# Offset convolution of two rows by four products instead of six, and the Gelu moved to the end of its slot

**Profile.** The page is one execution under the profiler, slowest core; times in us unless marked ns, Lnnn a source line. Parts: engine busy times, 40 slices in busy tenths (PEclk is TensorE's granted clock), DMA queues, the critical chain, the costliest instruction groups (busy, mean ns, idle before and its releaser), DMA issues.

```text
span 12497.8 us, 500766 instructions
## 1 busy us (share of the span) xinstructions
PE 10355.3 (83%) x187900; PEld 7789.2 (62%) x187900; DVE 7809.1 (62%) x11604; ACT 8591.7 (69%) x19604; POOL 6689.4 (54%) x6048
## 2 busy tenths in 40 slices
PE   3678888888888888888888888888888888882888
PEld 2346666666666666666666666666666666661667
DVE  6456667566666756666675665666576566751754
ACT  1347777777777777777777777777777777771777
POOL 0025555646555564655556465555656556566578
PEclk8779999999999999999999999999999999996999
DMA  4234444444444444444444444444444444441444
GB/s 136 57 77 117 116 116 117 113 117 114 116 118 116 115 112 118 113 114 116 114 113 118 117 114 115 115 116 111 117 117 113 117 116 114 114 115 40 112 122 117
DMA packets 1841852, 1394.44 MB, mean 112 GB/s; under 512 B 1036640, under 2 KB 1828960, under 8 KB 1836960
## 3 DMA queue, kind: packets, MB, share of 16 engines
q1 hardware_dynamic: 1834468, 1356.64, 42.6%
q0 software_dynamic: 4608, 2.37, 0.1%
HBM read 1182.07 MB, written 176.18 MB: 109 GB/s over the span
## 4 chain that ended last, share of the span: by engine, by line
PE 43%; DVE 13%; issue 12%; DVEq 9%; ACT 8%; SPq 5%; POOLq 4%; POOL 3%; DMA 2%; ACTq 1%
PE windows L1045 9%; PE bank_small L1003 6%; DVE bank_post L1557 6%; DVEq L1556 5%; PE bank_small L1059 5%; PE windows L1020 4%; DVE prod L1613 3%; PE bank_post L974 3%; PE bank_scores L920 2%; DVEq L1542 2%; POOLq L701 2%; ACT hats L1262 2%; PE bank_post L970 2%; PE bank_scores L929 1%; SPq L540 1%
## 5 line engine op out<-in xcount | busy, mean ns | idle before, releaser
L1613 DVE TENSOR_TENSOR prod<-windows,wy 128x640 f32<-128x640 f32 x4032 | 3289.4, 819 | 2718.5 <-PE windows L1020 2006.7
L700 POOL TENSOR_TENSOR prod<-prod 128x768 f32<-128x768 f32 x1344 | 2453.9, 1826 | 3956.6 <-DVE prod L1613 3954.8
L1045 PEld LDWEIGHTS windows<-fx,hats 64*56 64x56 f32 x129024 | 2574.8, 131 | 1406.5 <-issue 1310.7
L1045 PE MATMUL windows<-fx,hats 64*56 64x80 f32 x129024 | 3255.3, 240 | 191.0 <-issue 61.8
L1262 ACT ACTIVATE hats<-hats,cst 128x448 f32<-128x448 f32 x4032 | 2659.5, 660 | 345.4 <-DMA hats<-sample_columns 293.4
L1266 ACT ACTIVATE hats<-hats 128x448 f32<-128x448 f32 x4032 | 2293.6, 569 | 0.8
L1557 DVE SCALAR_TENSOR_TENSOR bank_post<-xpad,lepw,bank_post 128x448 f32<-128x448 f32 x2688 | 1850.1, 688 | 221.8 <-issue 0.4
L1003 PE MATMUL bank_small<-wom,ofp 128*128 128x216 f32 x8064 | 1757.3, 355 | 79.7 <-ACT rt L1316 77.2
L702 POOL TENSOR_TENSOR prod<-prod 128x384 f32<-128x384 f32 x1344 | 1495.7, 1113 | 192.9 <-issue 1.9
L705 POOL TENSOR_TENSOR val<-prod 128x384 f32<-128x384 f32 x1344 | 1437.7, 1070 | 268.6 <-issue 224.1
L1003 PEld LDWEIGHTS bank_small<-wom,ofp 128*128 128x128 f32 x8064 | 1437.1, 194 | 140.7 <-issue 101.9
(11 more groups left out here) (197 smaller groups left out, 12188.5 us busy)
## 6 DMA issues: line engine op xcount, KB each, us to landing
hats<-sample_columns SPq DMA_DIRECT2D x2688, 294.0 KB
ksel<-k_windows SPq DMA_DIRECT2D x3136, 32.0 KB
vsel<-v_windows SPq DMA_DIRECT2D x3136, 32.0 KB
fx<-map_columns SPq DMA_DIRECT2D x64, 420.0 KB
xpad<-in_x SPq DMA_DIRECT2D x17, 1568.0 KB, 11.1
q_windows<-qb SPq DMA_DIRECT2D x112, 224.0 KB, 2.8
k_windows<-kb SPq DMA_DIRECT2D x112, 224.0 KB, 3.3
v_windows<-vb SPq DMA_DIRECT2D x112, 224.0 KB, 3.2
```

What stands on the lines that cost most here:

```text
L700: pool.tensor_tensor(v[:, :, 0:n], v[:, :, 0:n], v[:, :, n:2 * n], ALU.add)
L1045: last[h] = pe.matmul(o[XP * part:XP * part + W], hat[:, W * part:W * (part + 1)], fx[XP * h:XP * h + XP, g, row:row + WR, :].rearrange("p ...
L1613: dve.tensor_tensor(o, x, w.unsqueeze(3).to_broadcast([128, 2, CP * WR, CG]), ALU.mult).then_inc(s_wm, 1)
```

**Timings so far.**

| | before |
|---|---|
| time, median of 3 (lowest to highest) | 12480.58 us (12480.57 to 12499.51) |
| profiled execution: time / span | 12499.66 / 12497.8 us |
| TensorE matmul busy | 10355.3 us (83%) |
| TensorE weight load busy | 7789.2 us (62%) |
| VectorE / ScalarE / GpSimd busy | 7809.1 / 8591.7 / 6689.4 us |
| chain that ended last | TensorE 43%, VectorE 13%, issue 12%, VectorE's queue 9%, ScalarE 8% |
| mean granted TensorE clock | 0.932 |

**Reference program.**

```
# layer 0: position conv, attention between chosen windows, and an MLP
x = x + dwconv3x3(x, pos_w, pos_b);  y = ln(x)
q, k, v = y @ qkv_w + qkv_b                     # 7 x 7 windows of 8 x 8 pixels
idx = top_k(mean(q) . mean(k), 4)               # 4 windows for each window
o = softmax(q k[idx]^T * scale) v[idx]          # 4 heads
x = x + (o + dwconv5x5(v, lepe_w)) @ wo
x = x + gelu(ln(x) @ mlp_w1 + b1) @ mlp_w2 + b2
# layer 1: deformable 3 x 3 convolution in 8 groups
feat_up = resize(feat_s)
arm = relu(conv1x1(x * (1 + gate(mean(x))), w_fsm))
off = relu(conv1x1(concat(arm, 2 * feat_up), w_off))
dy, dx, m = conv3x3(off, w_offmask) + b_offmask # 216 channels: the offset convolution
al = relu(deform_conv3x3(feat_up, dy, dx, sigmoid(m), w_dcn) + b_dcn)
out = al + x
```

**Change tried.** The four rows 4m to 4m+3 are now two tiles: the first has rows 4m and 4m+2, the second 4m+1 and 4m+3. GpSimd makes four combinations of padded feature rows (differences and a sum) for each block of four rows. Each is multiplied in three matmuls with a weight of its own, two of them combined once at the start. VectorE adds the four products up to the two tiles' offsets, in two reads and then four. Input rows and output are moved in blocks of four rows. The combined rows follow GpSimd's second group of row sums. The Gelu of step 7 runs at the end of ScalarE's slot, and the multiplication behind it is one slot later; the 25 taps of the 5 x 5 convolution are spread over 11 slots where there were 12.

```diff
+def first_row(t):
+    return 4 * (t // 2) + t % 2
+
+
+NBLK = NT // 2
+VCOMB = ((0, 2, ALU.subtract), (1, 3, ALU.subtract), (1, 2, ALU.add), (2, 1, ALU.subtract))
...
-LSL = BSL - 9
+LSL = BSL - 10
...
-            if 0 <= m < NB * BSL and m % BSL <= 9:
+            if 0 <= m < NB * BSL and m % BSL <= 10:
...
-            def load_tile(i, t):
+            def load_rows(i, m):
                 sp.wait_ge(s_xst, cnt(i, 16 * NB, 16 * NB))
                 hold(sp, "sp")
-                wait(sp, s_ost[t % 4], cnt(i, 16 * NT // 4, 16 * (t // 4)))
+                wait(sp, s_ost[m % 2], cnt(i, 16 * NBLK // 2, 16 * (m // 2)))
                 hold(sp, "sp")
-                sp.dma_start(xb[t % 4][:].rearrange("p h w -> p (h w)"),
-                             xdd[bass.ds(image(i), 1), :, 2 * t * W:2 * (t + 1) * W].rearrange("a p n -> p (a n)")
-                             ).then_inc(s_xl[t % 4], 16)
-
-            def store_tile(i, t):
-                sp.wait_ge(s_fin, cnt(i, NT, t + 1))
+                sp.dma_start(xb[m % 2][:].rearrange("p h w -> p (h w)"),
+                             xdd[bass.ds(image(i), 1), :, 4 * m * W:4 * (m + 1) * W].rearrange("a p n -> p (a n)")
+                             ).then_inc(s_xl[m % 2], 16)
...
+            def combine_rows(i, m, st):
+                pool.wait_ge(s_of, cnt(i, NB, combined_after(m) + 1))
+                wait(pool, s_om, cnt(i, 4 * NBLK, 4 * (m - 1) + st + 1))
+                a, b, op = VCOMB[st]
+                r = ofp[:, 0:PADR * XP].rearrange("p (r c) -> p r c", c=XP)
+                pool.tensor_tensor(vrows[:, st, 0:TP].rearrange("p (r c) -> p r c", c=XP),
+                                   r[:, 4 * m + a:4 * m + a + 3:2, :], r[:, 4 * m + b:4 * m + b + 3:2, :],
+                                   op).then_inc(s_vr, 1)
...
+                    if gi is not None and gt == 0:
+                        combine_rows(gi, 0, 0)
+                        combine_rows(gi, 0, 1)
                     if di is not None:
                         add_rows(di, t, 1)
+                    if ei is not None and et % 2 == 0 and et:
+                        combine_rows(ei, et // 2, 0)
+                        combine_rows(ei, et // 2, 1)
+                    if gi is not None and gt % 2 == 0:
+                        combine_rows(gi, gt // 2, 2)
+                        combine_rows(gi, gt // 2, 3)
...
-                elif k == 8:
+                elif k == 9:
...
-            def offsets(i, t, part):
-
-                if part == 0:
-                    pe.wait_ge(s_of, cnt(i, NB, min((2 * t + 2) // WS, NB - 1) + 1))
-
-                    wait(pe, s_fl, cnt(i, NT, t))
-                    wait(pe, s_rt, cnt(i, NT, t - 4))
-                for k in range(3 * part, 3 * part + 3):
-                    at = conv_rows(t)(k)
-                    mm = pe.matmul(bm[:, 0:3 * S], ofp[:, at:at + TP], wom[:, k, :], start=(k == 0), stop=(k == KK - 1))
-                if part == 2:
-                    mm.then_inc(s_om, 1)
+            def offsets(i, m, st):
+
+                bank = bs2 if m == 0 and st < 2 else bm
+                if st == 0 and m == 0:
+                    pe.wait_ge(s_os, cnt(i, P2, P2))
+                elif st % 2 == 0:
+                    wait(pe, s_fl, cnt(i, NT, 2 * m - 1 + st // 2))
+                    wait(pe, s_rt, cnt(i, NT, 2 * m - 5 + st // 2))
+                pe.wait_ge(s_vr, cnt(i, 4 * NBLK, 4 * m + st + 1))
+                for k in range(3):
+                    w = wg2[:, k, :] if st == 3 else wom[:, (0, 6, 3)[st] + k, :]
+                    mm = pe.matmul(bank[:, st % 2 * 216:st % 2 * 216 + 3 * S], vrows[:, st, k:k + TP], w,
+                                   start=(k == 0), stop=(k == 2))
+                mm.then_inc(s_om, 1)
 
             def turn_columns(i, t):
-                pe.wait_ge(s_pxy, cnt(i, NT, t + 1))
+                if t % 2 == 0:
+                    pe.wait_ge(s_pxy, cnt(i, NT, t + 2))
+                elif t < NT - 1:
+                    pe.wait_ge(s_oe, cnt(i, NBLK, t // 2 + 2))
                 pe.transpose(bm[0:S, 344:472], pxy[t % 4][:, S:2 * S], ident).then_inc(s_px, 1)
...
-                            row = 2 * t + k // 3 + part
+                            row = first_row(t) + k // 3 + 2 * part
...
-                        if fi is not None and q == OM:
-                            offsets(fi, ft, 2)
-                        if gi is not None and q >= Q - 2:
-                            offsets(gi, gt, q - Q + 2)
+                        if gi is not None and gt == 0 and q == 4:
+                            offsets(gi, 0, 0)
+                            offsets(gi, 0, 1)
+                        if ei is not None and et % 2 == 0 and et and q >= Q - 2:
+                            offsets(ei, et // 2, q - Q + 2)
+                        if gi is not None and gt % 2 == 0 and q >= Q - 2:
+                            offsets(gi, gt // 2, q - Q + 4)
...
-                elif k == 7:
-                    act.drain()
-                    act.activation(hid[:], hid[:], ACT.Gelu).then_inc(s_gl, 1)
-                    act.preload_act_table_set(exp_set)
+
+            def gelu(i):
+                act.drain()
+                act.activation(hid[:], hid[:], ACT.Gelu).then_inc(s_gl, 1)
+                act.preload_act_table_set(exp_set)
...
+                        if xi is not None and post_step(t * Q + q)[1] == 7:
+                            gelu(xi)
...
+            dve.tensor_tensor(wg2[:], wom[:, 0:3, :], wom[:, 6:9, :], ALU.add)
+            dve.drain()
+            dve.tensor_tensor(wom[:, 3:6, :], wom[:, 3:6, :], wg2[:], ALU.add)
+            dve.drain()
+            dve.scalar_tensor_tensor(out=wg2[:], in0=wg2[:], scalar=2.0, in1=wom[:, 3:6, :], op0=ALU.mult,
+                                     op1=ALU.subtract)
+            dve.drain()
+            dve.tensor_scalar(wg2[:], wg2[:], 0.5, None, ALU.mult)
+            dve.tensor_scalar(wom[:, 3:6, :], wom[:, 3:6, :], 0.5, None, ALU.mult)
...
-            def offsets(i, t):
-                dve.wait_ge(s_om, cnt(i, NT, t + 1))
-                wait(dve, s_vok, cnt(i, NT, t - 3))
-                dve.tensor_tensor(pxy[t % 4][:], bm[:, 0:3 * S], padd[:], ALU.add).then_inc(s_pxy, 1)
+            def offsets_outer(i, m):
+                bank = bs2 if m == 0 else bm
+                dve.wait_ge(s_om, cnt(i, 4 * NBLK, 4 * m + 2))
+                dve.tensor_tensor(upper[:], padd[:], bank[:, 0:3 * S], ALU.add)
+                dve.tensor_tensor(lower[:], padd[:], bank[:, 216:216 + 3 * S], ALU.subtract).then_inc(s_oe, 1)
+
+            def offsets_inner(i, m):
+                dve.wait_ge(s_om, cnt(i, 4 * NBLK, 4 * m + 4))
+                dve.tensor_tensor(upper[:], upper[:], bm[:, 0:3 * S], ALU.add)
+                dve.tensor_tensor(lower[:], lower[:], bm[:, 0:3 * S], ALU.add)
+                dve.drain()
+                wait(dve, s_vok, cnt(i, NT, 2 * m - 2))
+                dve.tensor_tensor(pxy[2 * m % 4][:], upper[:], bm[:, 216:216 + 3 * S], ALU.add)
+                dve.tensor_tensor(pxy[(2 * m + 1) % 4][:], lower[:], bm[:, 216:216 + 3 * S],
+                                  ALU.subtract).then_inc(s_pxy, 2)
...
-                        if fi is not None and q == OM + 1:
-                            offsets(fi, ft)
+                        if gi is not None and gt % 2 == 0 and q == (OM + 1 if gt else 5):
+                            offsets_outer(gi, gt // 2)
+                        if fi is not None and ft % 2 == 0 and q == OM + 1:
+                            offsets_inner(fi, ft // 2)
```

More of the change, by code:

```diff
@@ L65 @@
 P0 = A0 + BSL + 3
-G0 = P0 + 6 * BSL + 8
+G0 = P0 + 6 * BSL + 9
 O0 = (NT - 3) * Q
@@ L76 @@
 FXP = ((2, 16), (16, 31), (31, 45), (45, 60))
-FXT = tuple(-(-max(a - 7, 0) // 2) for a, _ in FXP)
-FXF = tuple((b - 1) // 2 + 1 for _, b in FXP)
-LSL = BSL - 9
+def first_row(t):
+    return 4 * (t // 2) + t % 2
+NBLK = NT // 2
+VCOMB = ((0, 2, ALU.subtract), (1, 3, ALU.subtract), (1, 2, ALU.add), (2, 1, ALU.subtract))
+FXT = tuple(min(t for t in range(NT) if first_row(t) + 8 >= min(a, 4 * NBLK + 5)) for a, _ in FXP)
+FXF = tuple(min([t for t in range(NT) if first_row(t) >= b] + [NT]) for _, b in FXP)
+LSL = BSL - 10
 SPARE = CP * WR * CG
@@ L135, in constants @@
     put("posadd", np.concatenate([dy, x[:, None] + (k % 3 - 1)[None], np.zeros((128, S))], 1))
-    put("kyrow", (k // 3 - 3)[None] + (half if SPLIT else 0 * half)[:, None])
+    put("kyrow", (k // 3 - 3)[None] + 2 * half[:, None])
     put("gidx", (PADR * G + g * PADR + 1)[None])
@@ L202, in build @@
         wom = sb("wom", [128, KK, 3 * S])
+        wg2 = sb("wg2", [128, 3, 3 * S])
         wdcn = sb("wdcn", [128, KK, C])
@@ L243, in build @@
         ofp = sb("ofp", [128, OFW])
+        vrows = sb("vrows", [128, 4, TP + 2])
+        upper = sb("upper", [128, 3 * S])
+        lower = sb("lower", [128, 3 * S])
         fx = sb("fx", [128, G, FXR, CG])
@@ L255, in build @@
```

(65 more changed lines are left out.)

**Forecast.** The prediction took TensorE to set most of the pace in the steady part. It summed 350 - 100 + 150 = 400 us off, to 12,080 us, 8 times in 10 between 11,850 and 12,330.

**After the run.** The edit cost 5.4% of the run time.

The changed kernel takes 13,160.73 us (median; 13,133.32 to 13,170.05) against 12,481.36 us before: a ratio of 1.0537, 95% interval 1.0518 to 1.0556, or 679 us more. The profiled execution's span is 13,164.3 us, 666.5 us longer.

A forecast was written before the change was run, and what follows sets the result against it.

The forecast's parts named there:

- Saved matmuls: TensorE's offset convolution: 2688 fewer matmuls at 218 ns, 586 us, of which about 60%, 350 us, was expected to show.
- The combined rows late "by a few tenths": GpSimd's queue: first combination ready just when TensorE asks, late by tenths with faster slots; 100 us charged together with VectorE's reads.
- strongest slower case: Combined rows 1 us late each tile (448 us), four-operation read delaying TensorE 1.5 us every second tile (336 us): about 12,680 us.
- VectorE's extra reads: VectorE reads the bank in six operations per two tiles, not two: 340 us more; 100 us charged together with the combined rows.
- The Gelu, 150 us: ScalarE's slot: Gelu behind its other work, one slot more for TensorE, removes about 150 of 249.5 us of TensorE's waiting.

**Why the prediction was wrong.**

The forecast was 400 us faster (12,080 us), and the kernel became 679 us slower. The main cause is two waits on GpSimd that the change brought in; they cost 704 us. In one TensorE waits for the combined rows, in the other VectorE waits to overwrite a buffer. With the combined rows made ahead of the second group of row sums the kernel took 12,670.8 us where the changed one took 13,160.73; with the second tile's offsets written three slots later as well, 12,456.77 us, the time of before (12,472.07 in that comparison). This last kernel is called the mended one below. It still misses the forecast by 377 us, and of these 326 us stay open (below).

**Saved matmuls, 350 us of 586.** The forecast counted 586 us of offset matmuls and let 60% show, as TensorE idles 13% of the time. The size held, but only in a kernel without those waits: multiplying every second product again in the mended kernel, so that a tile has nine matmuls as before, took the time from 12,456.77 to 12,818.51 us, 362 us. The reason for the 60% is not what the trace shows, so the size is partly luck: the repeated matmuls took 483 us and not 586, TensorE's idle time changed by only 29 us, and 85 us went through its other matmuls, which were shorter beside the fuller queue (8873.2 us for 8958.1, at a granted clock of 0.914 for 0.900).

**The combined rows late "by a few tenths", 100 us for this and VectorE's reads.** This is the step that failed: the first combination was to be ready just when TensorE asks for it. Instead TensorE waited 426.5 us for the rows. The step was read from one tile of the attention stretch, where row sums end at 5001.99 us and TensorE asks at 5002.41. There the two ends do nearly meet. But GpSimd's lag behind TensorE differs by stretch: after the change TensorE's wait for the rows is 7.1 us in the 500 us from 4800 to 5300 us, with attention, and 15.8 us in the 200 us from 4600 to 4800, without (TensorE's waits in the one stretch, then in the other):

```profile
PE bank_small L1042 <- POOL vrows L716: 7.1, 6, 2.2
```

```profile
PE bank_small L1042 <- POOL vrows L716: 15.8, 5, 5.5
```

Without attention slots are short (in a tile of 5420 to 5436 us, where TensorE waited 5.53 us, windows begin 1 to 2.2 us apart), and VectorE's position convolution stretches GpSimd's additions. The forecast's strongest slower case had priced this wait at 1 us in each tile, 448 us; moving the combinations alone gave back 490 us. That its size was near is partly luck, as the waits are not 1 us in each tile: there are 218 of them for 448 tiles, up to 5.6 us long.

**Two tiles' buffers written at once.** This was not in the forecast at all. The prediction counted the length of VectorE's four operations for two tiles and not what the last two wait for: the buffer of a tile that GpSimd has just added up. It is a wait of 2.0 us, 156 times, on VectorE, and 226.9 us of TensorE's waiting for the offsets behind it (18.8 us before). Writing the second tile's offsets three slots later gave 139 us by itself, and 214 us (12,670.8 to 12,456.77) once the combined rows were in time.

**VectorE's extra reads.** As many operations in the same slots, with the copy that the mended kernel has besides, added to the kernel before with only the Gelu moved, cost 124 us: 12,368.97 to 12,492.78. They add 400 us to VectorE's busy time (8209.7 less 7810.0). The forecast had 340 us of busy time and a share of 100 us for this and the rows together.

**The Gelu, 150 us.** Right in kind and too large: moved alone it made 12,368.97 us of 12,472.07, 103 us. TensorE's 249.5 us of waiting for it fell to 39.0 us there (26.7 us in the changed kernel), more than forecast, but its wait for the exponentials of the attention grew from 248.8 to 301.9 us.

**TensorE's clock.** The forecast left it out. In the changed kernel the same other matmuls took 9068.9 us for 8598.0, with a mean granted clock of 0.887 for 0.932. The two waits are only a part of that: in the mended kernel these matmuls still take 8958.1 us, at 0.900, so 111 of the 471 us went with the waits. The stretches of the changed kernel around a wait of 5.53 us (5429.95 to 5435.48 us) show what a wait does (busy us and records of TensorE, its weight loads, VectorE, ScalarE and GpSimd, then the granted clock):

```profile
5430.00:5434.00 4.00, 0.00 (x0) 0.00 (x0) 2.87 (x3) 2.64 (x6) 3.67 (x3) 1.00 0.01 4
5434.00:5438.00 4.00, 2.52 (x10) 1.92 (x13) 0.00 (x0) 0.00 (x0) 2.19 (x4) 0.53 0.00 0
5438.00:5440.00 2.00, 2.00 (x36) 1.82 (x36) 0.08 (x1) 0.00 (x0) 0.00 (x0) 0.50 0.03 8
5440.00:5442.00 2.00, 1.61 (x6) 1.20 (x5) 0.75 (x1) 0.82 (x2) 1.18 (x1) 0.74 0.27 42
5442.00:5444.00 2.00, 1.24 (x48) 1.05 (x52) 0.00 (x0) 0.00 (x0) 1.65 (x3) 1.00 0.99 211
```

TensorE stood still for over 5 us, and what came then ran at half clock, 0.50, until some time between 5440 and 5442 us: the six offset records took 2.53 us where 1.26 is usual, the 32 window records 1.33 us for 0.78. So this wait was paid a second time. Over the whole kernel, moving the combinations ahead took 355 us off TensorE's idle time and 163 us off its matmuls. The Trainium skill, "TensorE: Matmul & The Clock Gate", section "What's actually happening", names the two levels, 1.2 and 2.4 GHz, and says that a clock let down by idleness comes back with activity; the 0.50 behind the idle stretch and the 1.00 from 5442 us agree with it.

**What stays open.** With both waits mended the convolution half still brings no gain. From the Gelu alone, 12,368.97 us, the added reads (+124) and the saved matmuls (-362) would give 12,131 us; 12,456.77 was measured, 326 us more. The same 326 us lie between two measured kernels with as many matmuls and nearly as many VectorE operations: the mended one with its products repeated (12,818.51) and the one before with the Gelu moved and the reads added (12,492.78). So neither the missing matmuls nor the number of reads makes them.

TensorE's rows say where it lies: against the kernel with the reads added, the mended kernel's other matmuls take 8958.1 us for 8633.6, 324 us more at a clock of 0.900 for 0.930, and TensorE idles 2344.6 us for 2121.6, 223 us more, while the offset matmuls take 590 us less. The idle time is mostly two waits, for the heads scaled by VectorE and for ScalarE's copies of the windows (the kernel with the reads added, then the mended one):

```profile
PE bank_scores L921 <- DVE ob L1547: 212.1, 208, 2.2
PE windows L1046 <- ACT valt L1311: 21.1, 29, 2.8
```

```profile
PE bank_scores L957 <- DVE ob L1601: 325.5, 200, 3.1
PE windows L1086 <- ACT valt L1355: 126.2, 144, 4.9
```

Which remaining part (GpSimd's 896 combinations, the first slot left without offset matmuls, the blocks of four rows) lengthens these waits and lowers the clock was not tried.

**What to carry to other kernels.**

An operation added to an in-order queue is due when the work ahead of it is done: read that lag in the stretch where the queue is busiest, not in one convenient tile, and put the small operation ahead of the long one if its inputs allow it. Work done for two tiles at once also needs the buffers of two tiles at once, and so reaches one tile further back for a free one; list what each new write waits for, as well as how long it takes. When TensorE's long waits grow, add the half clock behind them to the price: here 163 us of longer matmuls came with 355 us of idle time.

**What the runs showed of the hardware.**

GpSimd's additions are stretched while VectorE's position convolution runs. In these rows of the changed kernel the 128x384 addition begun at 5425.60 us took 1.81 us beside an operation of line 1566, which reads two tensors of SBUF and had begun before it:

```profile
5425.38 1.15 DVE L1566 SCALAR_TENSOR_TENSOR xw<-xpad,posw,xw 128x896 f32<-128x896 f32 x1
5425.60 1.81 POOL L726 TENSOR_TENSOR prod<-prod 128x384 f32<-128x384 f32 x1
...
5427.61 1.00 POOL L729 TENSOR_TENSOR val<-prod 128x384 f32<-128x384 f32 x1 [0.20 <-issue]
5427.72 1.83 DVE L1566 SCALAR_TENSOR_TENSOR xw<-xpad,posw,xw 128x896 f32<-128x896 f32 x1 [0.46 <-issue]
```

In the last two it is the other way round: the addition had begun first and kept 1.00 us, and VectorE's operation took 1.83 us for 1.15. So of these pairs the one that began later was the one stretched. Beside taps of line 1616, whose second input is in PSUM, the additions kept 1.00 us, also the one that began while a tap ran (5312.89 us):

```profile
5311.69 1.00 POOL L726 TENSOR_TENSOR prod<-prod 128x384 f32<-128x384 f32 x1
...
5312.01 1.45 DVE L1616 SCALAR_TENSOR_TENSOR bank_post<-xpad,lepw,bank_post 128x448 f32<-128x448 f32 x2
...
5312.89 1.00 POOL L729 TENSOR_TENSOR val<-prod 128x384 f32<-128x384 f32 x1 [0.20 <-issue]
```

The Trainium skill, "SBUF — State Buffer", section "Who interferes with whom", says that a VectorE instruction with two SBUF inputs contends with a GpSimd instruction that reads SBUF, and that one with a single SBUF input, outside certain modes, doesn't; the 1.81 and the 1.00 us agree. The kernel before has the same contention (the same addition took 1113 ns on the mean before, and 1112 after); the change only put a waiting TensorE behind it.
